# Two of 128 rows per gathered tile fetched by the sync engine instead of by GpSimd's indirect gather

## What was changed

In every tile of the third pass, the indirect gather now fetches the rows of partitions 0 to 125. Those of partitions 126 and 127 are fetched by the sync engine: it reads the eight indices of a partition into eight registers, and issues one transfer per row with the register as its address, 16 per group. Each row is written as two halves of 384 bytes. This comes first in each turn of its loop, ahead of the wait for the group's gathers and the loads of the slot's next indices and edge attributes. TensorE and VectorE wait for these rows too. The sync engine's loop now runs over all groups, with the last ones fetching rows only.

```diff
+PI = P - 2
...
+        row_fetched = [sem(f"row_fetched{k}") for k in range(RING)]
...
+            row_regs = [sp.alloc_register(f"row{t}") for t in range(GT)]
+
+            def fetch_rows(g, k, i):
+                sp.wait_ge(pass3.idx_loaded[k], 16 * (i + 1))
+                sp.wait_ge(pass3.row_free[k], i + 1)
+                sp.nop(nofuse=True)
+                for p in range(PI, P):
+                    sp.load(row_regs, idx[p:p + 1, k, :])
+                    for t in range(tiles_of(g)):
+                        row = sp.snap(row_regs[t], min_val=0, max_val=NP - 1)
+                        sp.dma_start(hid[p:p + 1, k, t, 0:D2].rearrange("p (a f) -> p a f", a=2),
+                                     hidden_table[bass.ds(row, 1), :].rearrange("p (a f) -> p a f", a=2))\
+                            .then_inc(row_fetched[k], 16)
+
             def refill3(g, k, i):
+                fetch_rows(g, k, i)
+                if isinstance(g, int) and g >= NG - RING:
+                    return
                 sp.wait_ge(pass3.gathered[k], 16 * GT * (i + 1))
                 load_idx(g + RING, k)
 
                 sp.wait_ge(pre_summed, 2 * g + 2)
                 load_ea(g + RING, k)
-            over_groups(sp, refill3, NG - RING)
+            sp.wait_ge(node2.stored, 16 * NC)
+            over_groups(sp, refill3, peeled=1)
...
                     pool.indirect_dma_start(
-                        hid[:, k, t, 0:D2], None, hidden_table,
-                        bass.IndirectOffsetOnAxis(ap=idx[:, k, t:t + 1].bitcast(U32), axis=0),
+                        hid[0:PI, k, t, 0:D2], None, hidden_table,
+                        bass.IndirectOffsetOnAxis(ap=idx[0:PI, k, t:t + 1].bitcast(U32), axis=0),
                     ).then_inc(pass3.gathered[k], 16)
...
                 pe.wait_ge(ps.gathered[k], gathered_by(g, i))
+                pe.wait_ge(row_fetched[k], (P - PI) * gathered_by(g, i))
...
                 dve.wait_ge(pass3.gathered[k], gathered_by(g, i))
+                dve.wait_ge(row_fetched[k], (P - PI) * gathered_by(g, i))
```

## The program it belongs to

```python
src, dst = (edge_index[0], edge_index[1])
edge_input = jnp.concatenate([x[src], edge_attr], axis=-1)
messages = _gelu(edge_input @ mW1 + mb1) @ mW2 + mb2
gates = jax.nn.sigmoid(_gelu(edge_input @ gW1 + gb1) @ gW2 + gb2)
aggregated = jax.ops.segment_sum(messages * gates, dst, num_segments=x.shape[0])
combined = jnp.concatenate([x, aggregated], axis=-1)
update = _gelu(combined @ uW1 + ub1) @ uW2 + ub2
```

## The kernel as it stood

| | |
|---|---|
| median of 3 runs | 3400.25 us (3398.96 to 3402.44) |
| profiled execution, its own time | 3407.49 us |
| its span | 3405.7 us |
| GpSimd busy | 2294.1 us, 67% of the span |
| VectorE busy | 2095.2 us, 62% |
| TensorE matmul busy | 2502.6 us, 73% |
| granted TensorE clock, mean | 0.815 |
| share of the 16 DMA engines, third pass | 0.35 |

### One profiled run, no edit

How to read it: one execution, slowest core, us unless ns; L and a number is a source line. 1 busy time by engine, 2 the same in 40 slices (tenths; PEclk the granted TensorE clock), 3 DMA queues, 4 the chain that set the end, 5 groups by cost and what they waited for, 6 DMA issues and landing times. The chain is left out here.

```text
span 3405.7 us, 53318 instructions
## 1 busy us (share of the span) xinstructions
PE 2502.6 (73%) x15506; PEld 2120.0 (62%) x15507; DVE 2095.2 (62%) x4641; ACT 820.5 (24%) x1119; POOL 2294.1 (67%) x2263
## 2 busy tenths in 40 slices
PE   2999999997999975666666666666666666666665
PEld 1777777775777765656566565656656656565653
DVE  8999999986332254555555555555555555555557
ACT  2555555551000021121212121212121212112111
POOL 4665565506777716777777777777777777777755
PEclk6999999998999986776777767777677776867767
DMA  4644444416877723333333333333333333333321
GB/s 97 204 165 155 164 172 166 153 68 202 278 258 262 260 69 89 91 93 91 93 92 93 91 93 91 93 91 93 91 93 92 93 92 93 92 92 93 91 69 29
DMA packets 206842, 416.29 MB, mean 122 GB/s; under 512 B 76543, under 2 KB 158016, under 8 KB 193482
## 3 DMA queue, kind: packets, MB, share of 16 engines
q0 software_dynamic: 105024, 201.96, 23.2%
q1 hardware_dynamic: 101770, 213.75, 17.8%
HBM read 317.44 MB, written 98.09 MB: 122 GB/s over the span
## 5 line engine op out<-in xcount | busy, mean ns | idle before, releaser
L626 POOL DMA_INDIRECT room<-hidden_table,idx x1612 | 1525.5, 946 | 505.3 <-issue 490.8
L911 PE MATMUL psum<-w_edge_sb,ea_sb 128*128 128x192 f32 x3232 | 999.8, 496 | 520.2 <-DVE room L1557 518.7
L911 PEld LDWEIGHTS psum<-w_edge_sb,ea_sb 128*128 128x128 f32 x3232 | 923.2, 308 | 548.9 <-DVE room L1557 533.0
L710 PE MATMUL psum<-x,room 128*128 128x291 bf16 (+1 forms) x5488 | 767.4, 289 | 11.4 <-DVE x L1354 11.4
L1557 DVE TENSOR_TENSOR room<-room,psum 128x768 f32<-128x768 f32 x404 | 367.4, 951 | 657.7 <-DMA room<-hidden_table,idx 646.9
L589 POOL DMA_INDIRECT room<-x_table,row_index x480 | 541.1, 1127 | 299.8 <-issue 176.6
L1021 ACT ACTIVATE room<-room 128x768 f32<-128x768 f32 x404 | 340.6, 843 | 1401.4 <-DVE room L1557 1397.3
L710 PEld LDWEIGHTS psum<-x,room 128*128 128x128 f16 x5488 | 536.0, 98 | 171.7 <-DVE x L1354 12.9
L892 PE MATMUL psum<-room 128*97 128x64 f32 x3224 | 319.7, 253 | 199.0 <-DVE room L1578 198.9
L892 PEld LDWEIGHTS psum<-room 128*97 128x97 f32 x3224 | 296.4, 168 | 270.3 <-issue 207.2
L992 ACT CAST room<-psum 128x784 f16<-128x784 f32 x448 | 361.8, 812 | 355.8 <-PE psum L703 355.3
(11 more groups left out here) (177 smaller groups left out, 1187.5 us busy)
## 6 DMA issues: line engine op xcount, KB each, us to landing
counts<-room SPq DMA_DIRECT2D x52, 1568.0 KB, 5.2
room<-counts SPq DMA_DIRECT2D x52, 1568.0 KB
ea_sb<-in_ea SPq DMA_DIRECT2D x202, 128.0 KB
room<-hidden_table,idx POOLq DMA_INDIRECT x1612
room<-x_table,row_index POOLq DMA_INDIRECT x480
hidden_table<-room SPq DMA_DIRECT2D x7, 672.0 KB, 3.5
x_table<-x SPq DMA_DIRECT2D x1, 3601.5 KB, 23.7
x_table<-x SPq DMA_DIRECT2D x7, 514.5 KB, 4.9
```

Of the source, the lines that this page charges most:

```text
L626: pool.indirect_dma_start(hid[:, k, t, 0:D2], None, hidden_table, bass.IndirectOffsetOnAxis(ap=idx[:, k, t:t + 1].bitcast(U32), axis=0),). ...
L710: mm = nc.tensor.matmul(psum[0:CW, bank, 0:3 * width], slab[:, t * CW:(t + 1) * CW], x3[:, t, :, 0:width], start=(t == 0), stop=(t == NT - 1))
L911: mm = nc.tensor.matmul(pre_ps[h][:, t, :], ea_sb[:, k, h * P:h * P + P], w_edge_sb[:, t, :], start=True, stop=True)
```

## Measured

Slower: a run takes 1.7% more time than it did.

The changed kernel takes 3459.24 us (median of 4 runs, 3456.40 to 3464.11) against 3400.79 us in the same comparison: a ratio of 1.0174, 95% interval 1.0156 to 1.0191, so 58 us slower. The forecast was 3570 us, 170 us slower: the direction came out, the size was a third of it.

The account below looks back on a forecast made before the run. The prediction took the sync engine, at 10.9 us per group against GpSimd's 10.0, to become the third pass's limit: 3400 plus about 180 gives 3580 us. It forecast 3570 us, range 3370 to 3880.

Parts of the forecast that it names:

- Bounded by GpSimd, 10.0 us per group: Third pass: GpSimd's issuing of gathers sets the time, 1.25 us per tile and 10.0 us per group.
- 126 of 128 would save 15 ns, or nothing: Third-pass gathers on GpSimd: two rows fewer save 15 ns of 945, 24 us over 202 groups, or nothing.
- time by rows: Gathers on GpSimd: time proportional to rows, saving 0.12 us per group, 24 us over 202 groups.
- fixed time: Gathers on GpSimd: time independent of the number of rows, so fetching 126 instead of 128 saves nothing.
- The sync engine needs 10.9 us per group and becomes the limit: Sync engine, third pass: old loads, row transfers and register loads exceed 10.0 us, adding 0.9 us x 202, about 180 us.
- The 16 transfers: Sync engine, per group: row transfers with a computed address, estimated at 0.45 us each, 7.2 us for 16.
- The register loads: Sync engine, per group: two loads of eight registers, 16 values, taken as 2.5 us.
- The 8.7 us of room: Sync engine, per group: time available for the added work, 10.0 us less 1.2 for the two old loads.
- The way to the other side: Sync engine fits at 8.3 us, GpSimd stays the limit with shorter gathers: 3376 us; chance of faster 0.25.

## Afterwards

### Why the kernel became slower, and where the prediction missed

**The cause.** GpSimd's issuing of indirect gathers bounds the third pass, and a gather of 126 rows takes it longer than one of 128: 979 ns against 945. Over 1612 gathers that is 55 us of the measured 58. With the gathers of 126 rows alone, and nothing fetched by the sync engine, the kernel took 3456.76 us, a ratio of 1.0170 against the change's 1.0174. The sync engine's work, which was to be the whole cost, makes 2.5 us of difference between these two, within the noise.

**Bounded by GpSimd, 10.0 us per group: right**, and still true afterwards at 10.27 us, since its gaps stayed at 0.30 us.

Two steps failed, the price of the smaller gather and the sync engine's turn.

**"126 of 128 would save 15 ns, or nothing": wrong.** This term was to be between nothing and 24 us saved, and was 55 us lost. It held two cases, time by rows and fixed time, and left out a third, that the count's shape has a price. Fewer rows do save a little as long as the count is a multiple of 16: 128, 112 and 96 rows take 945, 923 and 910 ns, so 0.8 to 1.4 ns a row and not the 7.4 of a proportional split. Two rows would then have saved about 3 ns. But 126 and 120 rows take 979 to 983 and 980 ns, and 127 rows 2540 ns. What 126 and 120 share, and what sets 127 apart, is how they divide. By the sizes of the packets in the traces, 128 rows go out in 16 equal shares, 120 in 15, 126 in 14, and 127 in one. The Trainium skill, "DMA: Bandwidth & Descriptors", section "Why a DMA increments its semaphore by 16 and not by 1", says that a transfer is spread over the largest number of DMA engines up to 16 that divides the slowest dimension of both its sides. The shares in the packets agree with that rule, though the trace does not name a packet's engine. That the division costs GpSimd its time goes by the order of the six durations (16 shares 910 to 946 ns, 15 shares 980, 14 shares 983, one share 2540); how it comes to cost that is not shown. With 126 rows a gather has 48 packets as with 128, so their number is not the reason there.

**"The sync engine needs 10.9 us per group and becomes the limit", the term of 0.9 us x 202 = 180 us: wrong in size, and so in role.** In the changed kernel its turn is 10.27 us with 0.44 us of waiting for gathers, so its work is about 9.8 us and fits in the 10.0 of before. The 16 transfers were sized well: from one to the next it is 0.43 us, since eight take 3.24 us, against 0.45 assumed. The register loads were not: 16 transfers take 7.46 us in all, which leaves 0.98 us between the two eights, 0.2 of it the ordinary gap, so 0.8 us for eight registers; two such loads are about 1.6 us where 2.5 was taken. (The 8.7 us of room that the working gives are 8.8, 10.0 less 1.2; the sum does not use them.)

With the gathers put back to 128 rows and the sync engine still issuing its 16 transfers, the kernel took 3418.03 us, a ratio of 1.0048. The 18 us are mostly 16 pauses of GpSimd, one in twelve groups, and the sync engine did not fall behind between them. What makes them stays open. The changed kernel shows no such pause between 1500 and 3200 us. The two costs do not add: 0.5% alone and 1.7% alone gave 1.74% together.

**The end.** The sum said 3400 + 180, the forecast 3570, and 3400 + 58 was measured. The direction was right by luck, for a reason that the sum did not hold. The way to the other side had two conditions: the sync engine's work fits, and the gathers shorten by their two rows. The first held, at 9.8 us against the 8.3 assumed there; the second did not, as the gathers lengthened.

**The transfers do not slow GpSimd.** With 128-row gathers and all the sync engine's transfers beside them the gather's median was 946 ns, as without.

### What to carry to other kernels

Do not price a smaller indirect gather by its rows: keep the count a multiple of 16. Here the number of gathers cost far more than the rows in each, and a count that nothing up to 16 divides, 127, was a cliff. When work is split between two engines to relieve the one that bounds, ask two things: how long the rest takes in its new shape, and whether the helper's whole turn, its old duties included, is shorter than the bounding engine's. Even where it is, as here, the work beside it was not free: it cost 18 us with the gathers unchanged. A wait's named releaser is only what came last; take it away before believing that it sets the time.

### What the runs showed of the hardware

- GpSimd's time for one indirect gather of 768-byte rows: 96 rows 910 ns, 112 rows 923, 128 rows 946, 120 rows 980, 126 rows 983, 127 rows 2540 (medians), each followed by a gap of 0.30 us.
- One row less, 127 for 128, made the kernel 7373.36 us against 3409.89, with 368 packets per gather of the third pass ((620864 - 576 x 48) / 1612) in place of 48, and all 127 rows in one share. The same section of the Trainium skill's "DMA: Bandwidth & Descriptors" names an exception by which some direct copies from this path use all 16 engines even with 127 partitions; these indirect gathers show no sign of it, with their rows in 15, 14 and one share for 120, 126 and 127.
- A transfer of one 768-byte row with its address from a register takes the sync engine 0.43 us from one to the next, 0.23 us of it in the queue's own row, and loading eight registers from on-chip memory about 0.8 us.
- GpSimd's issuing can pause for about 1 us at a regular distance with the cause open: once in twelve groups of eight gathers with 128 rows and 16 row transfers beside them, once in 13 groups with 96 rows and none. With 128, 126, 120 and 112 rows and none beside them no gap was longer than 0.3 us between 1500 and 3200 us.
